# Linear attention: scores grouped by half tile, and v kept in one copy

## What was changed

The scores of one half of the tile are now formed for both heads of a pair in one matmul: its weights are the keys of the half, its moving operand is the even and the odd masked queries side by side, and the result lies as key by (head parity, query), 128 columns. v is then needed by key alone: it is copied out of PSUM once, into a store with the even heads and the odd heads apart and zeros between them, with no swap and no spreading. Scores times v is one matmul for each half, pair and parity, on the 64 rows of the half, and the two halves' outputs go to two PSUM banks. `add_to_state` uses the 64 rows of a half in place of 128 rows with zeros. ScalarE makes a third copy of the transposed queries, plain, in place of GpSimd's sum. The buffer of the output projection moves to bank 5, which the scores share, so the scores now wait for `y_used`.

```diff
-            def swap_v(n, p):
-                sp.wait_ge(v_used, n + 1)
-                for half in range(2):
-                    to, rows = (slice(h * HALF, (h + 1) * HALF) for h in (1 - half, half))
-                    sp.dma_start(v_parts[to, p, 1, :], v_parts[rows, p, 2 * half, :]).then_inc(v_swapped, 16)
...
-                nc.gpsimd.tensor_tensor(qT[:, p], qT_heads[:, :, 0, :], qT_heads[:, :, 1, :], ALU.add).then_inc(qT_summed, 1)
...
             def move_v(n, p):
                 act.wait_ge(v_ready, n + 1)
-                for half in range(2):
-                    rows = slice(half * HALF, (half + 1) * HALF)
-                    last = copy(v_parts[rows, p, 2 * half, :], b_v[rows], ACT.Copy)
-                last.then_inc(v_used, 1)
-            def spread_v(n, p):
-                act.wait_ge(v_swapped, 32 * (n + 1))
...
-                for odd in range(2):
...
-                    last = copy(v_pairs[rows, :, :, odd * HD:(odd + 1) * HD], src, ACT.Copy)
-                last.then_inc(v_spread, 1)
+                if at(n, 2):
+                    act.wait_ge(o_ready, n - 1)
+                copy(v_by_head(p), b_v.rearrange("p (a b c) -> p a b c", b=2, c=HD), ACT.Copy).then_inc(v_used, 1)
...
-                copy(qT_heads[:, :, 0, :], q, ACT.Copy, scale=const("even")).then_inc(qT_ready, 1)
-                copy(qT_heads[:, :, 1, :], q, ACT.Copy, scale=const("odd")).then_inc(qT_ready, 1)
+                copy(qT_heads[:, :, 0, :], q, ACT.Copy, scale=const("even"))
+                copy(qT_heads[:, :, 1, :], q, ACT.Copy, scale=const("odd"))
+                if at(n, 2):
+                    act.wait_ge(o_ready, n - 1)
+                copy(qT[:, p], q, ACT.Copy).then_inc(qT_ready, 1)
...
             def add_to_state(half, parity, slot):
-                                  feat_k(slot)[:, pair], v_parts[:, parity, 2 * half, pair], start=False, stop=True,
+                                  feat_k(slot)[rows, pair * PAIR:(pair + 1) * PAIR], v_by_head(parity)[rows, pair],
...
             def scores(t):
-                        column = (2 * k + half) * HALF
-                        for odd in range(2):
-                            for r in range(4):
-                                rows = slice(32 * r, 32 * r + 32)
-                                last = mm(b_scores[odd * HALF:(odd + 1) * HALF, r, column:column + HALF],
-                                          kT[rows, k, span], qT_heads[rows, k, odd, span], start=True, stop=True)
+                        for r in range(4):
+                            rows = slice(32 * r, 32 * r + 32)
+                            last = mm(b_scores[span, r, k * P:(k + 1) * P].rearrange("p (a q) -> p a q", a=2),
+                                      kT[rows, k, span], qT_heads[rows, k, :, span], start=True, stop=True)
...
-            def from_scores(o):
-                for half in range(2):
-                    for k in range(KT):
-                        for r in range(4):
-                            column = k * P + half * HALF
-                            last = mm(o[r * PAIR:(r + 1) * PAIR, column:column + HALF], v_pairs[:, half, 4 * k + r, :],
-                                      scores_sb[:, r, 2 * k + half, :], start=False, stop=True, skip_group_check=True)
+            def from_scores(o, parity, first):
+                for k in range(KT):
+                    for odd in range(2):
+                        for half in range(2):
+                            rows = slice(half * HALF, (half + 1) * HALF)
+                            for r in range(4):
+                                column = odd * DIM + (4 * k + r) * PAIR
+                                last = mm(o[r * PAIR:(r + 1) * PAIR, half, k * HALF:(k + 1) * HALF],
+                                          v_heads[rows, parity, column:column + PAIR], scores_sb[rows, r, 2 * k + odd, :],
+                                          start=first and half == 0 and k == 0 and odd == 0, stop=True, skip_group_check=True)
...
-                    pe.wait_ge(qT_summed, t)
...
-                    pe.wait_ge(v_spread, t)
...
+                        pe.wait_ge(y_used, t - 1)
                     scores(t)
```

More of the change, by code:

```diff
@@ L32 @@
 PAIR = 2 * HD
+VSTEP = DIM + HD
 LARGE_HALVES = (slice(DIM, DIM + FFN // 2), slice(DIM + FFN // 2, DIM + FFN))
@@ L96, in feat_k @@
             return feat[:, 1 + slot, :]
-        v_parts = sb("v_parts", [P, 2, 3, DIM])
-        v_pairs = sb("v_pairs", [P, 2, HEADS // 2, 2 * HD])
+        v_heads = sb("v_heads", [P, 2, 2 * VSTEP])
         den = sb("den", [P, HEADS])
@@ L146, in build_program @@
         x1_blocks = feat[:, 0:4, :].rearrange("p a d -> p (a d)")
-        x1T_flat = v_parts[:].rearrange("p a b d -> p (a b d)")[:, 0:KT * GROUP * P]
+        x1T_flat = v_heads[:].rearrange("p a d -> p (a d)")[:, 0:KT * GROUP * P]
         x1T = x1T_flat.rearrange("p (j k n) -> p k j n", j=GROUP, k=KT)
@@ L154, in build_program, with o_banks, v_by_head @@
         rstd2 = sb("rstd2", [P, GROUP])
-        b_qk, b_y, b_acc, b_o = bank[0:4]
+        b_qk, b_acc, b_bcast = bank[0], bank[1], bank[3]
         LAST = TILES - 1
         def y_bank(n):
-            return {LAST - 1: bank[4], LAST: bank[6]}.get(n, b_y)[:, 0:DIM]
-        def o_bank(n):
-            return (bank[5] if n == LAST else b_o)[:, 0:DIM]
+            return bank[{LAST - 1: 4}.get(n, 5)][:, 0:DIM]
+        def o_banks(n):
+            return psum[:, 6:8, 0:P] if n == LAST else psum[:, 2:4, 0:P]
+        def v_by_head(p):
+            return v_heads[:, p, :].rearrange("p (b x) -> p b x", b=2)[:, :, 0:DIM]\
+                .rearrange("p b (a y) -> p a b y", y=PAIR)[:, :, :, 0:HD]
         b_ksum = b_acc[:, 0:DIM]
@@ L189, in build_program @@
                              "factor_w_ready", "zeroed", "w_high", "w_low"))
-        (qT_summed, k_high, k_low, x_high, x_low, qk_ready, v_ready, qk_used, v_used, v_spread, v_swapped, acc_zeroed, ksum_zeroed,
+        (k_high, k_low, x_high, x_low, qk_ready, v_ready, qk_used, v_used, acc_zeroed, ksum_zeroed,
          roped_ready, exp_done, relu_done, feat_ready, carry_ready, ksum_ready, ksum_used, den_done,
@@ L194, in build_program @@
          scores_masked, o_ready, o_high, o_used, o_low, y_ready, y_used, y_added, stats1_ready) = (sem(n) for n in (
-             "qT_summed", "k_high", "k_low", "x_high", "x_low", "qk_ready", "v_ready", "qk_used", "v_used",
-             "v_spread", "v_swapped", "acc_zeroed", "ksum_zeroed", "roped_ready", "exp_done", "relu_done", "feat_ready", "carry_ready", "ksum_ready",
+             "k_high", "k_low", "x_high", "x_low", "qk_ready", "v_ready", "qk_used", "v_used",
+             "acc_zeroed", "ksum_zeroed", "roped_ready", "exp_done", "relu_done", "feat_ready", "carry_ready", "ksum_ready",
              "ksum_used", "den_done", "den_inv_done",
@@ L274, in next_tile @@
                 load_tile(t, p)
-            def swap_v(n, p):
-                sp.wait_ge(v_used, n + 1)
-                for half in range(2):
-                    to, rows = (slice(h * HALF, (h + 1) * HALF) for h in (1 - half, half))
-                    sp.dma_start(v_parts[to, p, 1, :], v_parts[rows, p, 2 * half, :]).then_inc(v_swapped, 16)
             def step(t):
-                if has(t, 0):
-                    swap_v(t, t % 2)
                 if has(t, 6):
@@ L295, in _ @@
                 gather(0, s, s, True)
-            tile_steps(step, first=-2, last=TILES - 1)
+            tile_steps(step, first=-2, last=TILES - 7)
             with sp.Fori(1, ROUNDS) as r:
@@ L393, in step @@
                     split_x(t + 4, (t + 4) % XRING)
-                if has(t, 0):
-                    sum_q(t, t % 2)
                 if has(t, 2):
@@ L401, in step @@
                     add_y(t - 2, t % 2, loads_of(t - 2))
-            nc.gpsimd.memset(v_pairs[:], 0.0).then_inc(zeroed, 1)
-            nc.gpsimd.memset(v_parts[:], 0.0).then_inc(zeroed, 1)
+            nc.gpsimd.memset(v_heads[:], 0.0).then_inc(zeroed, 1)
             nc.gpsimd.memset(exponent[:], -0.5).then_inc(zeroed, 1)
@@ L409, in _ @@
             pool.wait_ge(var1_ready, 1)
-            pool.wait_ge(zeroed, 3)
+            pool.wait_ge(zeroed, 2)
             nc.gpsimd.tensor_tensor(rstd1[:], var1[:], exponent[:], ALU.pow).then_inc(rstd1_ready, 1)
@@ L429, in move_v @@
                 act.wait_ge(v_ready, n + 1)
-                for half in range(2):
-                    rows = slice(half * HALF, (half + 1) * HALF)
-                    last = copy(v_parts[rows, p, 2 * half, :], b_v[rows], ACT.Copy)
-                last.then_inc(v_used, 1)
-            def spread_v(n, p):
-                act.wait_ge(v_swapped, 32 * (n + 1))
-                if at(n, 1):
-                    act.wait_ge(o_ready, n)
-                for odd in range(2):
-                    rows = slice(odd * HALF, (odd + 1) * HALF)
-                    src = v_parts[rows, p, odd:odd + 2, :].rearrange("k h (a b c) -> k h a b c", b=2, c=HD)[:, :, :, odd, :]
```

(82 more changed lines are left out.)

## The computation

```python
# x: (8, 1024, 256)
q, k, v = split(x @ w_qkv); q, k = rope(q), rope(k)
q = elu(q * SCALE) + 1; k = elu(k * SCALE) + 1
def step(carry, qkv_t):                 # over the 1024 tokens
    kv, ks = carry
    kv = kv + einsum('bhd,bhm->bhdm', kt, vt)
    ks = ks + kt
    denom = maximum(einsum('bhd,bhd->bh', qt, ks), 1e-06)
    return (kv, ks), einsum('bhd,bhdm->bhm', qt, kv) / denom[..., None]
x = layernorm(x + out @ w_out)
x = layernorm(x + gelu(x @ W1) @ W2)    # W = sum_k softmax(top32)_k A_k B_k
```

## Where the time went without the edit

| what | value |
|---|---|
| time, median of 3 | 927.67 us |
| profiled execution's own time, its span | 921.68 us, 919.9 us |
| TensorE matmul busy | 869.9 us (95%), 14144 instructions |
| TensorE weight load busy | 746.7 us (81%) |
| VectorE busy | 679.2 us (74%) |
| ScalarE busy | 560.0 us (61%) |
| GpSimd busy | 340.6 us (37%) |

### One profiled run, no edit

One profiled execution on the slowest core, in us unless ns is written; L12 is line 12 of the kernel. 1 busy time (PEld: TensorE's weight loads), 2 busy tenths in 40 slices (PEclk: granted clock), 3 DMA queues, 4 the chain that ended last, 5 costly groups with the idle time before them and its releaser, 6 DMA issues.

```text
span 919.9 us, 35195 instructions
## 1 busy us (share of the span) xinstructions
PE 869.9 (95%) x14144; PEld 746.7 (81%) x14144; DVE 679.2 (74%) x1520; ACT 560.0 (61%) x1294; POOL 340.6 (37%) x408
## 2 busy tenths in 40 slices
PE   3799999999998999999799999999999999999996
PEld 2688888888887888888677997888888888888885
DVE  5688888888887888787566656777777777777764
ACT  3688888888887888787655553444444444444441
POOL 3477777777777777766240000000000000000000
PEclk9899999999999999999999999999999999999998
DMA  5422222222221222211289842222222222222221
GB/s 174 107 67 63 70 61 67 60 68 61 68 72 56 60 68 64 64 56 27 72 217 229 220 101 70 69 68 68 68 68 68 68 68 70 69 69 70 70 53 34
DMA packets 110951, 74.14 MB, mean 81 GB/s; under 512 B 71012, under 2 KB 104420, under 8 KB 110820
## 3 DMA queue, kind: packets, MB, share of 16 engines
q1 hardware_dynamic: 110820, 72.24, 29.6%
HBM read 39.18 MB, written 8.39 MB: 52 GB/s over the span
## 4 chain that ended last, share of the span: by engine, by line
issue 56%; PE 19%; ACT 10%; POOL 10%; DMA 2%; SPq 1%; DVE 1%; POOLq 0%; ACTq 0%; DVEq 0%
PE psum L890 8%; POOL scratch L353 5%; PE psum L967 3%; ACT v_pairs L444 3%; POOL qT L373 3%; POOL w_hl L364 2%; ACT scratch L459 2%; PE psum L945 2%; ACT qT_heads L489 2%; ACT qT_heads L490 2%; PE psum L932 2%; PE psum L989 2%; PE psum L979 1%; PE psum L939 1%; ACT v_parts L432 1%
## 5 line engine op out<-in xcount | busy, mean ns | idle before, releaser
L890 PE MATMUL psum<-wqkv_hl,w_hl 128*128 128x512 f32 (+1 forms) x1536 | 348.5, 375 | 12.9 <-DVE wqkv_hl L621 9.1
L890 PEld LDWEIGHTS psum<-wqkv_hl,w_hl 128*128 128x128 f32 x1536 | 264.1, 191 | 61.1 <-issue 11.5
L1147 PE MATMUL psum<-w_hl,split_store 128*128 128x512 f32 x512 | 181.7, 399 | 0.0
L415 POOL TENSOR_TENSOR rstd<-var,exponent 128x4 f32<-128x4 f32 x16 | 16.1, 1008 | 428.5 <-DVE var L692 428.5
L588 ACT ACTIVATE split_store<-psum 128x512 fp32r<-128x512 f32 x128 | 76.8, 600 | 140.8 <-PE psum L890 140.7
L1149 PE MATMUL psum<-w_hl,split_store 128*128 128x256 f32 x512 | 143.8, 281 | 0.0
L855 DVE TENSOR_TENSOR split_store<-scratch,split_store 128x512 fp32r<-128x512 f32 x128 | 85.8, 685 | 46.1 <-ACT scratch L592 46.0
L1147 PEld LDWEIGHTS psum<-w_hl,split_store 128*128 128x128 f32 x512 | 96.3, 188 | 24.0
L703 DVE TENSOR_TENSOR scores_sb<-psum,const_sb 128x1024 f32<-128x1024 f32 x64 | 78.3, 1224 | 31.8 <-PE psum L967 31.8
L1080 PE MATMUL psum<-split_store 128*128 128x256 f32 (+1 forms) x576 | 92.9, 322 | 5.3 <-DVE split_store L738 5.3
L1149 PEld LDWEIGHTS psum<-w_hl,split_store 128*128 128x128 f32 x512 | 96.8, 189 | 0.8
(11 more groups left out here) (100 smaller groups left out, 1463.4 us busy)
## 6 DMA issues: line engine op xcount, KB each, us to landing
slot<-factors SPq DMA_DIRECT2D x64, 320.0 KB, 4.3
xT_in<-xT SPq DMA_DIRECT2D x64, 128.0 KB, 2.9
stream<-x SPq DMA_DIRECT2D x64, 128.0 KB, 2.9
v_parts<-v_parts SPq DMA_DIRECT2D x128, 64.0 KB, 2.0
scratch<-stream SPq DMA_DIRECT2D x16, 512.0 KB, 3.0
out<-stream SPq DMA_DIRECT2D x16, 512.0 KB, 2.9
v_parts<-feat SPq DMA_DIRECT2D x240, 32.0 KB, 1.9
slot<-w_qkv SPq DMA_DIRECT2D x2, 384.0 KB, 3.9
```

What stands on the lines that cost most here:

```text
L890: product = mm(to, left[a], right[b], start=start and first and i == 0, stop=(last and i == 2) or not start, skip_group_check=not start)
L1147: mm(to.rearrange("p (a n) -> p a n", a=2), high, w2_hl[:, :, f, :], start=(f == 0), stop=True, skip_group_check=True)
```

## Forecast, written ahead of the run

TensorE was taken to bound the attention stage; matmuls perhaps 3 us worse over 64 tiles, against 1 to 4 us back at the start, left about the earlier time: 927 us, range 912 to 947 us.

## On the chip

New time over old: 1.0085, so slower.

The changed kernel takes 936.11 us (median of 4 runs, 931.69 to 942.54) against 928.24 us before (4 runs, 926.69 to 931.22): a ratio of 1.0085 with a 95% interval of 1.0045 to 1.0125, so slower by a little under one per cent.

The account below looks back on a forecast made before the run.

Parts of the forecast that it names:

- TensorE bounds the attention stage: Attention stage, 100 to 200 us: TensorE busy 97.24 of 100 us, so ScalarE, GpSimd and DMA work removed saves nothing there.
- 1 to 4 us would come back at the start: From 20 to 60 us, where TensorE is busy 33.56 of 40 us, the work removed elsewhere was to save 1 to 4 us.
- priced the short matmuls per instruction and not per column: Short matmuls in each tile: about 14 to 17 ns each whatever their columns; scores fall to 0.5 us, scores times v rises to 0.9.
- The sum of the terms: Scores and scores times v in each tile: nearly zero together, perhaps 0.05 us worse, times 64 tiles 3 us.
- The way to slower: 128-column matmuls cost twice as much, scores stay at 0.9 us, 0.45 us lost per tile: about 955 us; slower overall: 0.36.
- The step that failed: Closing sum for the whole kernel: 3 us worse from the matmuls, 1 to 4 us back at the start, about 927 us.
- the way to a gain: Gaps of issue on TensorE (one of 0.38 us) shrink with fewer transfers about, for about 917 us; faster overall: 0.36.

## Looking back

### Why the prediction was partly right, and where it failed

The main cause of the slowdown is the supply of instructions to TensorE. Its matmuls became slightly cheaper (a tile step without a pause took 6.23 us in place of 6.30), but it stood still for its next 256 instructions for 19.6 us among the tiles in place of 10.4 us, in 27 gaps in place of 15; every such gap ended 1.2 to 1.6 us after a 16,384-byte packet of its program had landed. Two of the long gaps were followed by a granted clock of 0.50, which cost 2.9 us more, and a further gap of 2.1 us stood behind the tiles.

The prediction said that TensorE bounds the attention stage and that what ScalarE, GpSimd and the DMA lose is off the path there. That held: ScalarE lost 56.6 us and GpSimd 49.3 us of work, and the time did not fall. With the sum of the queries alone put back on GpSimd the kernel took 939.53 us, so the third copy on ScalarE, too, is off the path.

It said that 1 to 4 us would come back at the start. When the loop over tiles was under way, at the running sum of the fourth tile, the profiled execution had gained 1.8 us (39.55 against 41.38 us). Four variants of the changed kernel had gained 1.3, 0.3 and 0.1 us or lost 1.8 us at that point, so no run shows this term to be more than chance.

It priced the short matmuls per instruction and not per column: scores from 0.9 to 0.5 us a tile, scores times v from 0.45 to 0.9. Measured were 0.62 and 0.67 us (the 0.93 us that it read for the old scores belong to one of the longer steps; most take 0.84 us). The rule was too crude both ways: matmuls of 128 columns in the scores took 19 ns each where those of 64 columns took 13 in most steps, and scores times v, on half the rows and in turn over eight tiles of the array, about 10 ns each where they took 14. The sum of the terms was nearly right, by luck in that the two errors have opposite signs: zero or 0.05 us worse was forecast, and a tile step without a gap came out 0.07 us shorter. The way to slower that the prediction named, scores that stay at 0.9 us, did not happen.

The step that failed is the last one: the sum closed with the matmuls, as if the gaps of issue (times at which TensorE stands still and waits for nothing that the profile names) would stay as they were, and the only place where they appeared was the way to a gain, where they were to shrink with fewer transfers about. The DMA share did fall, from 0.23 to 0.15 between 100 and 200 us, and the gaps nearly doubled, from 10.4 to 19.6 us, with the packets taking 1.08 us in place of 1.05. What the runs point to is how many instructions stand close together and how quickly they run. The short matmuls of a tile are 160 records, 320 instructions with their weight loads, in both kernels. The quickest 128 of a tile's matmuls in a row, which with their weight loads are the 256 instructions of a packet, started within 1.76 us before and 1.57 us after, while a packet that ended a gap of the changed kernel needed 2.2 to 2.7 us from its start to use. Two runs bear that out. With the output projection moved between the short matmuls, so that the quickest 128 took 2.44 us, the gaps fell to 5.1 us (the time to 929.76 us only, since that order made a step without a gap 0.29 us longer). With scores times v slowed from 0.67 to 0.78 us by its order alone (the quickest 128 in 1.70 us) the gaps fell to 15.1 us and the time stayed at 936.22 us; this is the weaker evidence, since three kernels with the same short matmuls differed by 3.7 us in their gaps. Moving the whole program by half a packet lowered neither the time nor the gaps among the tiles (935.51 us, 23.3 us of gaps), so these are not a chance of where the packets' borders fall; the one gap of 2.1 us behind the tiles was missing there and may be such a chance.

Open is how the size of the gaps follows. Slowing a step to the length of before took away 4.5 of the 9.2 us. The quickest 128 matmuls put the kernels in the order of their gaps (2.44, 1.76, 1.70 and 1.57 us with 5.1, 10.4, 15.1 and 19.6 to 23.3 us), but no run changed that time alone, and which part of the change did how much of it was not isolated. The measured 936.11 us lie inside the range of 912 to 947 us that was given, but 9 us above the likeliest time.

### What to carry to other kernels

Where an unrolled program keeps an engine busy with matmuls of 10 to 20 ns, gaps called issue are a term of their own in the sum: compare the time of the quickest 256 instructions in a row with the time that a packet of the program needs from its start to use. Making such a run quicker can hand the gain straight to the gaps, or more than that. Long matmuls in between shortened them here, from 19.6 to 5.1 us, at a price that has to be weighed. Freeing engines that were off the path was worth nothing here: ScalarE and GpSimd lost about 50 us of work each, and the time did not fall.

### What the runs showed of the hardware

A gap of issue behind a packet of 16,384 bytes ended 1.1 to 1.6 us after the packet had landed, over all 128 gaps among the tiles of the six profiles, although the packet itself took about 1.1 us; from the packet's start to use it was 2.2 to 3.2 us. The quickest 128 matmuls of a tile and the longest gap of the same profile added up to 3.3 to 3.5 us in all six (1.57 and 1.73 us in the changed kernel, 2.44 and 1.01 us with the output projection between the short matmuls). Eight tiles of the array in place of four gave little: 64 matmul records of 64 rows and 64 columns took 0.67 us when eight tiles took turns and 0.78 us with four. A block of long matmuls between short ones cost more: six matmul records of the output projection took 0.90 us there and 0.70 us beside other long ones. The granted clock fell to 0.50 after gaps of 1.48 and 1.73 us in the changed kernel and stayed at 1.00 after gaps of 1.49 and 1.53 us in the kernel before.
